# Moving PSUM evictions, reciprocals and filler matmuls in a two-attention decoder layer

## What was changed

The ring gives the first two key projections the two transposes' banks (5 and 6), the last value projection of the cross-attention moves from the first stage into the second, the keys' transpose goes behind all queries into bank 1, and the queries' projections come one step later. On ScalarE the evictions of fillers stand ahead of the step's exponentials, except for the first keys. On VectorE the reciprocals of the first stage stand behind maxima and bias product, the work on the box features is spread otherwise over the steps, and the next pass's geometry and the normalising for the feed-forward move. The absolute distances of the next pass move on ScalarE to behind the first cross queries. Both engines keep their half of the copies of the transposed weights.

```diff
--- before.py
+++ after.py
@@ -205,21 +205,21 @@
...
         SPARE, TRANSPOSED = 4, (5, 6)
-        USES = ([("a", 5)] + [("a", SPARE)] * 7
+        USES = ([("a", 5), ("a", 6)] + [("a", SPARE)] * 5
                 + [("v", 0), ("v", 1)] + [("v", 2)] + [("v", 5), ("v", 6)] + [("v", SPARE)]
...
                 + [("a", SPARE)] + [("v", 2), ("v", 3)] + [("a", SPARE)] + [("v", 0), ("v", 1)]
-                + [("a", SPARE)] + [("v", 5), ("v", 6)] + [("a", SPARE)] * 2
-                + [("a", 5)] + [("a", SPARE)] * 5 + [("a", 0)]
+                + [("a", SPARE)] + [("v", 5), ("v", 6)] + [("a", SPARE), ("a", 5)]
+                + [("a", SPARE)] * 6 + [("a", 0), ("a", 1)]
                 + [("v", 1), ("v", 0)]
...
         RING, BANK = [who for who, _ in USES], [bank for _, bank in USES]
-        XK, XV = (0, 1, 2, 3), (4, 5, 6, 7)
-        REL = (8, 11, 14, 16, 18, 21, 24, 27)
-        PNT, OUT1, X1T = 10, 13, 20
-        XQ = (23, 26, 29, 30)
-        KV, XNT, KT, SS, SST, OUT2 = 31, 32, 34, 38, 39, 40
-        QRY = (33, 35, 36, 37)
+        XK, XV = (0, 1, 2, 3), (4, 6, 5, 30)
+        REL = (7, 10, 13, 15, 17, 20, 23, 26)
+        PNT, OUT1, X1T = 9, 12, 19
+        XQ = (22, 25, 28, 29)
+        KV, XNT, KT, SS, SST, OUT2 = 31, 32, 37, 38, 39, 40
+        QRY = (33, 34, 35, 36)
 
...
@@ -315,10 +315,10 @@
...
                 sp.dma_start(x_t, a["x_t"][b + 1]).then_inc(s_xt, 16)
+                sp.wait_ge(s_ring_v, taken(b, OUT1))
+                sp.dma_start(x_in, a["x"][b + 1]).then_inc(s_x, 16)
                 sp.wait_ge(s_ring, through(b, XV[3]))
                 sp.dma_start(ctx_t, a["ctx_t"][b + 1]).then_inc(s_ctx, 16)
-                sp.wait_ge(s_ring_v, taken(b, OUT1))
-                sp.dma_start(x_in, a["x"][b + 1]).then_inc(s_x, 16)
                 sp.wait_ge(s_ring, through(b, REL[7] + 1))
...
@@ -420,6 +420,7 @@
...
                     pe.wait_ge(s_ring_v, taken(b - 1, SST))
+                    pe.wait_ge(s_ring_a, taken(b - 1, KT))
                 if p >= 2:
...
@@ -478,11 +479,10 @@
...
                     if i == 0:
-                        pe.wait_ge(s_ring_a, taken(b, XK[0]))
+                        pe.wait_ge(s_ring_a, taken(b, XK[1]))
                     if i == CH:
                         pe.wait_ge(s_ring_v, taken(b, REL[7] + 1))
-                        if not last:
-                            pe.wait_ge(s_ring_a, taken(b, KV))
+                        pe.wait_ge(s_ring_a, taken(b, XQ[3]))
                     if i >= 1:
...
@@ -539,15 +539,17 @@
...
                         scores1(b, s)
-                    if s == 1 and b >= 1:
+                    if s == 2 and b >= 1:
                         pe.wait_ge(s_ring_v, through(b - 1, OUT2, "v"))
...
                         project(b, XK[s], xwk, s, ctx_t)
-                    elif s < CH:
-                        cross_values(s - 4)
+                    elif s < CH - 1:
+                        cross_values((0, 2, 1)[s - 4])
+                    if s == CH - 1:
+                        use(b, OUT1)
+                        first_out(0)
                     if s == CH:
-                        use(b, OUT1)
-                        for c in range(3):
+                        for c in range(1, 3):
                             first_out(c)
...
@@ -599,7 +601,7 @@
...
                     if p == 4:
-                        pe.wait_ge(s_ring_a, taken(b, XQ[3]))
+                        pe.wait_ge(s_ring_a, taken(b, XV[3]))
                     if p >= 2:
...
@@ -618,25 +620,27 @@
...
                         project(b, XQ[2], xwq, 2, xc_t)
+                    if s == 1:
+                        project(b, XQ[3], xwq, 3, xc_t)
                     if s == 2:
-                        project(b, XQ[3], xwq, 3, xc_t)
+                        cross_values(3)
                     if not last:
-                        if s == 2:
+                        if s == 3:
                             kv(b)
-                        if s == 3:
+                        if s == 4:
                             tokens_t(b)
-                        if s == 4:
+                        if s == 5:
                             queries(b, 0)
                         if s == 6:
-                            keys_t(b)
                             queries(b, 1)
...
                             queries(b, 3)
+                            keys_t(b)
                     if s == CH:
-                        pe.wait_ge(s_ring_a, taken(b, XQ[3] if last else QRY[2]))
+                        pe.wait_ge(s_ring_a, taken(b, XV[3] if last else QRY[2]))
                         for c in range(3):
...
@@ -661,10 +665,9 @@
...
             pe.wait_ge(s_nk, 1)
-            queries(-1, 0)
+            for n in range(4):
+                queries(-1, n)
             keys_t(-1)
-            for n in range(1, 4):
-                queries(-1, n)
 
...
@@ -903,11 +906,11 @@
...
                 for s in range(STEPS):
+                    if 1 <= s < CH:
+                        maxima(b, s, then)
                     if 1 <= s <= CH:
...
                         nc.vector.reciprocal(rec[:, s - 1, :], psum_e[:, s - 1, :]).then_inc(s_rec, 1)
-                    if 1 <= s < CH:
-                        maxima(b, s, then)
                     if 2 <= s < CH + 2:
...
@@ -915,27 +918,20 @@
...
                         log_widths(b - 1, then)
-                        scaled(b - 1, 0, then)
-                        whole_turns(b - 1, 0, 0, then)
-                    if s == 2:
-                        whole_turns(b - 1, 0, 1, then)
-                        scaled(b - 1, 1, then)
+                    if s in (1, 4, 7):
+                        scaled(b - 1, s // 3, then)
+                    if s in (2, 5, 8):
+                        whole_turns(b - 1, s // 3, 0, then)
+                    if s in (3, 6, 8):
+                        whole_turns(b - 1, min(s // 3 - 1, 1) if s < 8 else 2, 1, then)
+                    if s == CH + 1:
+                        scaled(b - 1, 3, then)
+                        whole_turns(b - 1, 3, 0, then)
+                    if s == CH + 2:
+                        whole_turns(b - 1, 3, 1, then)
                         if b >= 1:
...
                             normalise([x2[:, NT * (b - 1) + t, :] for t in range(NT)], x1).then_inc(s_seq, 1)
-                    if 3 <= s < 5:
-                        whole_turns(b - 1, 1, s - 3, then)
-                    if s == 5:
-                        scaled(b - 1, 2, then)
-                    if 6 <= s < CH:
-                        whole_turns(b - 1, 2, s - 6, then)
-                    if s == CH:
-                        scaled(b - 1, 3, then)
-                        whole_turns(b - 1, 3, 0, then)
-                    if s == CH + 1:
-                        whole_turns(b - 1, 3, 1, then)
-                        if not last:
-                            geometry(b, then)
 
...
@@ -947,9 +943,14 @@
...
                 statistics(x1, then)
-                relational(2, 0)
+                if last:
+                    relational(2, 0)
+                else:
+                    geometry(b, then)
                 dve.wait_ge(s_rstd, powers(b, LN1_POW))
                 normalise([x1[:, t, :] for t in range(NT)], x1).then_inc(s_x1, 1)
+                if not last:
+                    relational(2, 0)
                 relational(2, 1)
...
@@ -985,9 +986,9 @@
...
                             tokens(b)
-                        if s == 3:
+                        if s == 4:
                             key_norms(b, then)
-                        if s == 5:
+                        if s == 6:
                             keys(b)
...
@@ -1269,6 +1270,10 @@
...
                 for s in range(STEPS):
+                    if 1 <= s < 4:
+                        keys(s)
+                    elif 4 <= s < CH - 1:
+                        cross_values((0, 2, 1)[s - 4])
                     if s < CH:
...
@@ -1281,69 +1286,65 @@
...
                                                      accum_out=psum_e[:, s, j:j + 1]).then_inc(s_exp, 1)
+                    if s == 0:
+                        keys(0)
                     if 2 <= s < CH + 2:
                         take_probs(s - 2, 3 * P)
-                    if s < 4:
-                        keys(s)
-                    elif s < CH:
-                        cross_values(s - 4)
                     if s == CH:
...
                         sine(1)
-                    if s == CH + 1:
+                    if s == CH + 2:
                         sine(2)
...
 
-                if not last:
-                    distances(b, 0)
-                    distances(b, 1)
                 o = bank(b, X1T)
...
                 if not last:
-                    distances(b, 2)
+                    distances(b, 0)
                 cross_queries(1)
+                if not last:
+                    distances(b, 1)
 
...
                     i = CH + s
+                    if s == 2:
```

(42 more changed lines are left out.)

## The computation

```python
# x [8, 256, 256]; ctx [8, 256, 256]; boxes [8, 256, 4]; H = 16 heads of 64
def layer(x, ctx, boxes):
    x = layernorm(x + attn(x))          # self-attention, one shared k/v head, 2 null keys, prefix-causal mask
    x = layernorm(x + xattn(x, ctx, ctx, boxes))
    x = layernorm(x + ffn(x))           # 8 trees of depth 7, 255 nodes each
    return x

def attn(x):
    k, v = split(x @ Wkv); xn = layer_norm(x) * gamma; q = xn @ Wq
    k, v = [null_k; k], [null_v; v]
    q, k = l2norm(q) * q_scale, l2norm(k) * k_scale
    sim = einsum('bhid,bjd->bhij', q, k) * 8.0
    sim = where(causal_mask, neg, sim)
    return softmax(sim) @ v -> [b, n, H*64] @ Wout

def xattn(queries, keys, values, boxes):
    emb = box_relational_embedding(boxes)            # sin and cos of 100 * log distances and widths
    g = relu(einsum('bnmd,hd->bhnm', emb, Wg) + bg)
    q, k, v = queries @ Wq.T + bq, keys @ Wk.T + bk, values @ Wv.T + bv
    a = q @ k.T / sqrt(64)
    mn = softmax(log(clip(g, 1e-6)) + a)
    return (mn @ v) @ Wo.T + bo
```

## Baseline

| | before |
|---|---|
| median of 3 runs | 1414.48 us (1413.4 to 1416.74) |
| profiled execution's own time | 1413.08 us |
| span of the trace | 1411.3 us |
| mean granted TensorE clock | 0.929 |
| TensorE matmul busy | 1180.3 us (84%) |
| VectorE busy | 849.6 us (60%) |
| ScalarE busy | 644.6 us (46%) |
| GpSimd busy | 349.3 us (25%) |

### Its profile

The page is one execution under the profiler, slowest core; times in us unless marked ns, Lnnn a source line. Parts: engine busy times, 40 slices in busy tenths (PEclk is TensorE's granted clock), DMA queues, the critical chain, the costliest instruction groups (busy, mean ns, idle before and its releaser), DMA issues.

```text
span 1411.3 us, 19459 instructions
## 1 busy us (share of the span) xinstructions
PE 1180.3 (84%) x7089; PEld 827.9 (59%) x7105; DVE 849.6 (60%) x1980; ACT 644.6 (46%) x1535; POOL 349.3 (25%) x443
## 2 busy tenths in 40 slices
PE   4279887978797979688968897888788879999997
PEld 3156664656475747465756575656565656666665
DVE  4767657774767476657756675577566653334343
ACT  1454555465545555565456555654555342211211
POOL 0631333133313330333034303331342130000000
PEclk9689998999998989899989998999899999999999
DMA  6120100010001000100100010001000300000000
GB/s 233 30 52 16 26 9 1 16 28 7 1 16 34 1 1 20 30 0 8 32 10 1 9 34 8 1 8 26 1 1 1 124 1 0 0 15 16 0 16 15
DMA packets 14777, 30.05 MB, mean 21 GB/s; under 512 B 4762, under 2 KB 8602, under 8 KB 13082
## 3 DMA queue, kind: packets, MB, share of 16 engines
q1 hardware_dynamic: 14682, 28.80, 6.7%
HBM read 25.03 MB, written 3.77 MB: 20 GB/s over the span
## 4 chain that ended last, share of the span: by engine, by line
PE 55%; DVE 19%; ACT 12%; issue 7%; POOL 5%; SPq 1%; DMA 0%; another core or an unknown queue 0%; POOLq 0%; DVEq 0%; ACTq 0%
PE psO L363 8%; PE psO L530 8%; PE psT L496 6%; PE psS L709 6%; PE psO L734 6%; PE psO L514 5%; ACT ee L1281 5%; ACT ee L1315 4%; DVE ee L970 4%; POOL q_r L1417 4%; DVE nmx L979 3%; PE psS L464 3%; PE psO L523 3%; DVE sbias L883 3%; PE psT L464 2%
## 5 line engine op out<-in xcount | busy, mean ns | idle before, releaser
L1440 POOL TENSOR_TENSOR ee<-ee,rec 128x512 f32<-128x512 f32 (+1 forms) x256 | 236.4, 934 | 223.3 <-DVE rec L974 223.3
L895 DVE COPY pt<-psT 128x512 f32<-128x512 f32 (+1 forms) x128 | 79.8, 623 | 238.9 <-PE psT L496 237.6
L1281 ACT ACTIVATE ee<-psS,sbias,q_r 128x130 f32<-128x130 f32 (+1 forms) x256 | 127.9, 510 | 145.0 <-DVE sbias L883 145.0
L496 PE MATMUL psT<-ident,ee 128*128 128x128 f32 x896 | 138.9, 303 | 55.2 <-issue 50.4
L496 PEld LDWEIGHTS psT<-ident,ee 128*128 128x128 f32 x896 | 122.7, 160 | 91.5 <-issue 82.4
L1315 ACT ACTIVATE ee<-psS,nmx 128x256 f32<-128x256 f32 x256 | 100.5, 476 | 126.7 <-DVE nmx L979 126.7
L514 PE MATMUL psO<-pt,v 128*64 128x256 f32 (+1 forms) x1024 | 127.0, 369 | 0.0
L1396 ACT ACTIVATE g<-psS,inb 128x512 f32<-128x512 f32 x64 | 43.8, 687 | 168.4 <-DVE g L1135 151.2
L709 PE MATMUL psS<-g,w_a 128*128 128x512 f32 x256 | 116.6, 598 | 0.9 <-ACT g L1386 0.9
L734 PE MATMUL psO<-w_b,g 128*128 128x256 f32 x512 | 115.6, 379 | 0.0
L734 PEld LDWEIGHTS psO<-w_b,g 128*128 128x128 f32 x512 | 97.3, 190 | 16.1
(11 more groups left out here) (182 smaller groups left out, 2161.5 us busy)
## 6 DMA issues: line engine op xcount, KB each, us to landing
w_b<-lr_d SPq DMA_DIRECT2D x24, 192.0 KB
inb<-in_x SPq DMA_DIRECT2D x8, 256.0 KB, 2.6
inb<-in_x_t SPq DMA_DIRECT2D x8, 256.0 KB, 2.7
inb<-in_box_i SPq DMA_DIRECT2D x8, 256.0 KB, 3.5
inb<-in_ctx_t SPq DMA_DIRECT2D x8, 256.0 KB, 2.7
w_a<-in_w_in SPq DMA_DIRECT2D x1, 2048.0 KB, 8.6
w_b<-in_w SPq DMA_DIRECT2D x1, 2048.0 KB, 8.3
out<-g SPq DMA_DIRECT2D x16, 128.0 KB, 1.8
```

Of the source, the lines that this page charges most:

```text
L496: mm = nc.tensor.transpose(psT[:, hh, lo:lo + P], src, ident[:, :])
L895: nc.vector.tensor_copy(pt[:, i % 2, 1, 0:n], psT[:, 1, 0:n]).then_inc(s_ptv, 1)
L1281: nc.scalar.activation(ee[:, s % 3, t, hh, 0:n], psS[:, 2 * (s % 2) + hh, lo:lo + n], ACT.Exp, bias=sbias[:, s, j:j + 1], scale=q_r[:, t, ...
L1440: return nc.gpsimd.tensor_tensor(dst, ee[:, i % 3, t, :, lo:lo + n], rec[:, i, 2 * t:2 * t + 2].unsqueeze(2).broadcast_to([P, 2, n]), ALU. ...
```

## On the chip

The edit saved 13.3% of the run time.

The changed kernel takes 1225.78 us (median of 4 runs, 1224.49 to 1226.08) against 1413.94 us before in the same comparison (1411.96 to 1416.74). The ratio is 0.8666 with a 95% interval of 0.865 to 0.8683: 188 us less.

The account below looks back on a forecast made before the run. The prediction took TensorE to bound the eight passes, busy 84% of the span. Its terms, 45 + 30 + 12 = 87 us off 1414.5, gave 1327 us; it predicted 1328 us, range 1288 to 1376 us.

Parts of the forecast that it names:

- the four waits for banks: TensorE's waits before transposes (50.4 us), for key evictions (30.6, 23.9) and keys' transpose eviction (28.2), 133.1 us, all acted on.
- the second stage gives 45 us: Second stage's two stalls, about 10 us a pass: 6.5 us counted back, 45 us over seven passes.
- the first stage gives 30 us: First stage's key waits of 54.5 us: 30 us counted back, as VectorE's fillers and the query norms' power remain.
- shorter idle time spares 12 us of slow matmuls: TensorE's matmuls slowed behind waits: shorter idle spares 1.5 us a pass, 12 us added.
- ScalarE, waiting for the fillers' matmuls ahead of its exponentials, might lengthen the steps: All 16 pair steps a pass stretched by 1.2 us would lose 154 us, ending near 1435 us; slower given 0.05.

## Review

### Why the forecast of a gain was right and its size less than half

The forecast was 87 us less, 1328 us, with a range down to 1288 us. Measured were 188 us less, 1225.78 us.

**The main cause.** TensorE waited for PSUM banks that ScalarE emptied late, in both stages, and behind 29 of the 30 waits of 3 us and more in its passes the next matmuls were slowed by the low clock. The trace before has 231.0 us of span without TensorE busy, the one after 105.4 us; and TensorE's own busy time fell from 1180.3 to 1118.8 us for the same 7089 recorded matmuls. These are 125.6 us and 61.5 us, together the whole 187 us by which the span fell. By stage, eight first stages (the self-attention, up to the copy of its transposed tokens) gave about 120 us (70.8 to 55.7 us on the mean), 16 us of it a value projection that moved out, and seven second stages (the cross-attention) about 66 us (67.3 to 57.9 us), although that projection moved in.

**That the four waits for banks go (two for keys, one before the second stage's first transposes, one before its queries): right.** With nothing but ScalarE's evictions moved ahead of the exponentials in the kernel before, it took 1333.23 us, 78 us less. With the whole change but ScalarE's order in the first stage and VectorE's order and fillers there, it took 1298.94 us, 115 us less. The transposes' wait of up to 6.0 us and the 28.2 us before the queries are gone from the trace after. How much each edit of the second stage gave was not run apart.

**That the second stage gives 45 us: nearly right.** The forecast took 6.5 of 10 us a pass, since the loop of 4.43 us a pair is kept and a loaded step of TensorE would exceed it. (It called the loop's last part the bias product; it is the product with the relational weights `g`.) Both hold: the first pairs still start 4.43 us apart, and the loaded steps behind them take 4.88 us, TensorE's work alone. Idle time in a second stage fell by 8.0 us in the pass looked at (11.65 to 3.63 us), over all seven from 78.5 to 25.5 us, 53 us.

**That the first stage gives 30 us: the first failed step.** It counted 54.5 us of waits for keys, left out the 25.7 us of waits for cross-attention values that stood in the same list, and then nearly halved the rest, because VectorE's fillers and GpSimd's power of the query norms were thought to remain in the way. Measured, the idle time in a first stage fell from 10.6 to 1.5 us, 9.1 us a pass or 72 us in eight. The power did stay (6.34 us in both kernels), but neither kept the waits from going: with ScalarE's evictions alone moved, and VectorE's order and fillers as before, TensorE's idle time already fell by 56.1 us (231.0 to 174.9 us) and its busy time by 24.1 us. And VectorE did not remain as it was: its 128x4 bias product, on which the exponentials wait, took 952 ns on the mean and takes 163 ns now. In the kernel before it stands beside a GpSimd product (start, us):

```profile
630.00 0.68 DVE L878 TENSOR_REDUCE nmx<-psS 128x2 f32<-128x516 f32 x1
630.72 1.06 DVE L883 TENSOR_TENSOR sbias<-nmx,q_r 128x4 f32<-128x4 f32 x1
630.73 1.04 POOL L1440 TENSOR_TENSOR ee<-ee,rec 128x512 f32<-128x512 f32 x1
631.82 0.46 ACT L1281 ACTIVATE ee<-psS,sbias,q_r 128x130 f32<-128x130 f32 x1 [1.53 <-DVE sbias L883]
```

The product ends at 631.78 us with GpSimd's at 631.77 us, and 0.04 us later the exponentials start. So it is in 57 of the 64 bias products: 1.06 or 1.07 us, each beside such a GpSimd product; the other seven, with none beside them, took 0.16 or 0.17 us. It is the reciprocal that releases GpSimd; behind the bias product it no longer does so in time to hold it up. In the changed kernel the same thing happens to a filler on which no exponential waits, 1.22 us long where it was 0.43 us:

```profile
645.25 0.16 DVE L886 TENSOR_TENSOR sbias<-nmx,q_r 128x4 f32<-128x4 f32 x1
645.41 0.18 DVE L913 RECIPROCAL rec<-psum_e 128x4 f32<-128x4 f32 x1
...
646.54 1.04 POOL L1440 TENSOR_TENSOR ee<-ee,rec 128x512 f32<-128x512 f32 x1
646.65 1.22 DVE L826 TENSOR_SCALAR xn<-feat 128x512 f32<-128x512 f32 x1
```

The Trainium skill, page "SBUF — State Buffer", section "Who interferes with whom", says that a VectorE instruction with two SBUF inputs, or one in a 2-port mode, and a GpSimd instruction that reads SBUF exclude each other for the whole instruction, the first to issue winning, while a reduction never contends. The trace agrees on who is stretched: the product of two SBUF tiles and the filler that only reads one SBUF tile and writes another are, and the reduction from PSUM beside a running GpSimd product stays at 0.68 us. On the order it agrees for the filler, which starts 0.11 us behind GpSimd; the bias product starts by the trace within 0.01 us of GpSimd's product, so its rows don't show who came first.

This order is worth 38 us when it alone is changed in the kernel before (1373.41 us), and 24 us when it alone is undone in the changed kernel (1250.1 us). It is a second cause, smaller than the banks, and it overlaps with them: both orders of the first stage together gave 94 us, where 78 and 38 us alone would add to 117 us.

**That shorter idle time spares 12 us of slow matmuls: the second failed step.** It was 61.5 us. The forecast took the extra 1.5 us of one slow projection of queries as the cost of a whole pass, but a pass had several. In one pass of the kernel before, projections of keys took 3.41 us, of values 3.10 us and of queries 3.53 us, where the same work takes 1.99, 1.94 and 1.99 us, and the transposes behind the wait of 6.0 us took 1.94 us instead of 1.04 us. The windows show the clock at each end of the queries' wait (TensorE busy is the second number, the granted clock the last but two):

```profile
590.00:594.00 4.00, 3.51 (x26) 2.23 (x26) 3.45 (x12) 2.68 (x7) 2.04 (x2) 1.00 0.11 24
594.00:597.80 3.80, 0.00 (x0) 0.03 (x1) 1.65 (x6) 1.94 (x5) 2.04 (x2) 0.97 0.12 44
597.80:601.40 3.60, 3.60 (x11) 2.90 (x12) 0.00 (x0) 0.00 (x0) 0.00 (x0) 0.56 0.02 5
601.40:606.00 4.60, 4.60 (x32) 3.32 (x31) 3.36 (x11) 2.37 (x5) 1.39 (x2) 1.00 0.00 0
```

TensorE worked at 1.00 (2.4 GHz), stood idle, came back at 0.56 (for the most part at 1.2 GHz), and was at 1.00 again in the next stretch. The Trainium skill, page "TensorE: Matmul & The Clock Gate", section "What's actually happening", states that the low clock is the default and that activity releases it. The trace agrees: 0.56 behind the wait, and 1.00 once TensorE was busy again.

The sum of the waits does not tell the clock. With VectorE's order alone TensorE's idle time fell from 231.0 to 190.9 us, but waits of 2.1 to 2.2 us in front of the projections and the long ones of the second stage stayed, and the clock stayed too (0.923). Nor does the length of a single wait tell it near 2 us: in the kernel before, the output projection behind a wait of 2.13 us ran at full speed, twelve matmuls in 2.86 us, where such twelve take 2.76 us in the changed kernel without a wait.

```profile
670.09 2.86 PE L530 MATMUL psO<-w_a,o_t 128*128 128x256 f32 x12 [2.13 <-ACT v L1267]
```

In the changed kernel and in those with one order undone, where no wait of a pass is longer than 2.0 us, the clock is 0.983 or 0.984.

**That ScalarE, waiting for the fillers' matmuls ahead of its exponentials, might lengthen the steps: it did not.** It does wait for the values' matmuls now (31.9 us over all passes, where it was nothing); for the self-attention's queries it waits 22.7 us, less than the 36.5 us of before. But the stages got shorter, not longer, and in the loaded steps of a second stage the chain is TensorE's own work, without the exponentials.

What stays open: the banks of the first keys, the spread of VectorE's fillers, the move of the distances and the second stage's edits were not run alone, so their shares are known only together with the rest.

### What to carry to other kernels

When the engine that bounds a kernel waits for buffers, count every wait of the same kind in its list, and add the slow clock behind the long waits apart, by their number in a pass; here that was a third of the gain. Put evictions that free a bank ahead of work whose result is needed later, and give the first fillers banks of their own (a part of this change that was not run alone). Start GpSimd only behind VectorE's short instruction on which others wait: the collision then falls on a filler.

### What the hardware showed that was not expected

- A VectorE product of 128x4 elements took 1.06 us beside a GpSimd product of 1.04 us and 0.16 us otherwise; the tiny instruction took the length of the large one.
- Each side can lose: in the changed kernel GpSimd's own 128x4 product, started while VectorE's 1.67 us filler ran, took 1.18 us instead of 0.20 us, and its mean rose from 202 to 331 ns:

```profile
642.49 1.67 DVE L819 SCALAR_TENSOR_TENSOR feat<-feat,fconst,kl_i 128x1024 f32<-128x1024 f32 x1
643.04 1.18 POOL L1440 TENSOR_TENSOR pn<-ee,rec 128x4 f32<-128x4 f32 x1
```

- With VectorE's order alone changed, eight matmuls behind a wait of 2.18 us took 3.41 us, as long as behind one of 3.82 us in the kernel before; in the kernel before, four matmuls of 512 columns behind a wait of 1.08 us took 1.98 us and twelve of 256 columns behind one of 2.13 us took 2.86 us, both full speed.
